# Four graph layers on 8 cores: the last layer's attention is built transposed, its rows are normalized in the sums of the hops, and x3 of six pairs is turned by blocks and DMA

## The chip, the cores and the metric

One Trainium2 chip, all 8 cores. Each core works on 8 pairs of graphs by itself; no data passes between cores. The metric is the device time of the slowest core in microseconds, as the median of several executions; in one further execution the hardware profiler recorded the core that ended last.

## The reference, cut to what matters

There are 128 graphs of 128 nodes with 256 features, and an adjacency per graph. Four layers follow each other; each is added to its input and normalized over the features. The change is in the fourth (and in how its input x3 comes to TensorE).

```python
x = layernorm(x + L0(x, adj))           # mean over neighbours, then relu
x = layernorm(x + L1(x, adj, mask))     # softmax over a graph's nodes
x = layernorm(x + L2(x, adj))           # two hypergraph convolutions; its result is x3
# L3, with X = x3 and A = adj:
Xw = X @ Wv + bv
sj, si = Xw @ aw[:256], Xw @ aw[256:]
e = leaky_relu(sj[None, :] + si[:, None] + ab, 0.2)
alpha = A * exp(e)
T = alpha / (alpha.sum(-1, keepdims=True) + 1e-12)
H = 0; Xk = X
for k in range(3):
    H = H + Xk @ Wk[k] + bk[k]
    Xk = T @ Xk
x = layernorm(x + relu(H))
```

The kernel evaluates H from the inside: T (T (X Wk[2]) + X Wk[1]) + X Wk[0] + the biases. "xw2" is X Wk[2], "hop" is the inner sum of hop one, "hop zero" is the outer sum.

## The kernel before

A core's 8 pairs (2 graphs each, so a tile of 128 nodes x 512) go through the layers as named tasks, such as hop_one:3 (task and pair). Which task stands where on each engine is written out in five strings, PE_ORDER, DVE_ORDER, ACT_ORDER, POOL_ORDER and SP_ORDER (SP issues every DMA); PE_ORDER also names one of 8 PSUM banks for each task. An engine does its tasks strictly in that order and waits on semaphores for the task that makes its input and for the reader that frees its buffer or bank. SBUF buffers are shared units too, with their own strings (UNIT_...).

A float32 product is done as three products of rounded parts, hi x hi, hi x lo and lo x hi (`three`, L722 to L724), so each matrix that TensorE reads is first split: "round" writes hi (mostly ACT), "split" or "lower" writes what is left (DVE or POOL). All pairs interleave, with early pairs ahead. The last product of layer 2 is convolve:7 (pair 7); after it the core has only layer 3 to do, and this last stretch is where the change sits.

Layer 3 of a pair before: flip_x3 turns x3 on TensorE (L742, four transposes), round_x3T (ACT) and split_x3T (DVE) split it. hop_two_a and hop_two_b make xw2 and the two scores of each node, bias_scores (L1375), round_xw2 and split_xw2 follow. spread_scores, sum_edges, exp_edges (ACT), weigh_edges (DVE, L1389, multiplies by adj and sums the rows), invert_rows (L1395), norm_rows (ACT, L1153) make T; flip_edges (TensorE, L949) turns it, round_edgesT and split_edgesT split it. hop_one (12 products by weights and 6 over edges into one bank) is split by round_hop and split_hop; hop_zero adds two bias products (L967), 12 by weights and 6 over edges. sum_out (L1419), stats_out (L1254), moments_out (L1262), root_out (POOL, L656 to L661), make_out (ACT) and store end a pair. Pair 7 ends one graph at a time: zero_a and zero_b (L977 is their bias product), sum_a and sum_b (L1403 to L1405), root_a and root_b (L673, L674), make_a and make_b (L1278), store_a and store_b (L548).

## Time and profile before

| what | value |
|---|---|
| median of 3 runs | 212.52 us (212.36 to 213.32) |
| the profiled execution | 213.9 us |
| its span on core 5, the slowest | 212.1 us (other cores 209.4 to 211.0) |
| busy on core 5: PE, DVE, ACT, POOL | 199.6, 152.8, 145.1, 123.5 us |

Busy time is the union of an engine's instructions; the span runs from the first to the last instruction of the core, and the execution's own time is 1.8 us longer than it. In the views, a chain is followed back from the last instruction, at each step to what released it; an engine line with "<-" names what it waited for.

### The profile page before, as it was taken

How to read it: one execution, taken by the hardware profiler on the slowest of the kernel's cores; microseconds unless marked ns; L12 is line 12 of the kernel's file. 1: busy time of each engine (PE TensorE's matmuls, PEld its weight loads, DVE VectorE, ACT ScalarE, POOL GpSimd, SP SyncE). 2: the span in 40 equal slices, each digit the busy share in tenths (PEclk: the TensorE clock that was granted, in tenths of full speed). 3: DMA queues.
4: the chain of work that ended last, by engine and by line, in shares of the span. 5: the costliest groups of instructions: out<-in, count | busy, mean ns of one | idle time of the engine just before them, and what ended most of it. 6: DMA issues, size and time to landing. Idle time of an engine off the chain costs nothing.

```text
span 212.1 us, 4755 instructions; the slowest of 8 cores (209.4 to 212.1 us)
## 1 busy us (share of the span) xinstructions
PE 199.6 (94%) x1536; PEld 192.2 (91%) x1536; DVE 152.8 (72%) x518; ACT 145.1 (68%) x330; POOL 123.5 (58%) x233
## 2 busy tenths in 40 slices
PE   4399999999999999999999999999999999999980
PEld 4299999999899997999898999899999999999980
DVE  1225688658539576999799999996997883695472
ACT  4448889998984587767647494983479886554332
POOL 3175989999899999365546546945384020031343
PEclk9959999999999999999999999999999999999996
DMA  5999876327320000000000000000000011002113
GB/s 119 257 244 336 223 216 169 105 59 258 112 72 5 0 2 3 0 0 3 2 0 5 0 0 0 5 25 5 11 14 3 25 53 51 28 3 99 49 53 148
DMA packets 10261, 14.62 MB, mean 69 GB/s; under 512 B 1398, under 2 KB 5884, under 8 KB 10236
## 3 DMA queue, kind: packets, MB, share of 16 engines
q1 hardware_dynamic: 10236, 14.31, 22.8%
q8 instruction: 13, 0.21, 0.4%
q14 instruction: 12, 0.10, 0.2%
HBM read 12.21 MB, written 2.10 MB: 67 GB/s over the span
## 4 chain that ended last, share of the span: by engine, by line
PE 91%; DMA 4%; DVE 1%; POOL 1%; issue 0%; SPq 0%; POOLq 0%; ACT 0%
PE bank L722 24%; PE bank L723 24%; PE bank L724 24%; DMA xT_in<-in_nodes_t 4%; PE bank L742 3%; PE bank L838 3%; PE bank L879 3%; PE bank L898 3%; PE bank L869 2%; PE bank L949 1%; PE bank L942 1%; PE bank L752 1%; PE bank L967 1%; PE bank L761 0%; PE bank L772 0%
## 5 line engine op out<-in xcount | busy, mean ns | idle before, releaser
L722 PE MATMUL bank<-w_hi,units_split 128*128 128x256 f32 (+1 forms) x160 | 51.4, 321 | 3.1 <-DVE units_split L1412 3.1
L723 PE MATMUL bank<-w_lo,units_split 128*128 128x256 f32 (+1 forms) x160 | 49.8, 311 | 0.0
L724 PE MATMUL bank<-w_hi,units_split 128*128 128x256 f32 (+1 forms) x160 | 49.8, 311 | 0.0
L1239 DVE TENSOR_TENSOR units_split<-bank,units_split 128x512 fp32r<-128x512 f32 x40 | 26.8, 682 | 12.4 <-ACT units_split L1040 9.8
L722 PEld LDWEIGHTS bank<-w_hi,units_split 128*128 128x128 f32 x160 | 31.4, 196 | 4.4 <-issue 3.3
L724 PEld LDWEIGHTS bank<-w_hi,units_split 128*128 128x128 f32 x160 | 31.3, 195 | 1.4
L723 PEld LDWEIGHTS bank<-w_lo,units_split 128*128 128x128 f32 x160 | 31.3, 196 | 1.1
L656 POOL TENSOR_TENSOR mean_minus<-moments,minus_one 128x2 f32<-128x2 f32 x31 | 6.1, 198 | 41.1 <-DVE moments L1262 41.0
L1050 ACT ACTIVATE units_middle<-units_middle,offset,rstd 128x256 f32<-128x256 f32 x48 | 26.1, 595 | 5.5 <-POOL offset L661 5.3
L1040 ACT ACTIVATE units_split<-bank 128x512 fp32r<-128x512 f32 x40 | 23.6, 599 | 8.6 <-PE bank L724 6.9
L658 POOL TENSOR_TENSOR rstd<-variance_eps,minus_half 128x2 f32<-128x2 f32 x39 | 27.1, 694 | 3.1
L1254 DVE BATCH_NORM_STATS2 stats<-units_middle 128x6 f32<-128x256 f32 x48 | 17.6, 412 | 2.0 <-POOL units_middle L682 1.8
L722 PE MATMUL bank<-units_split,units_split_half 128*128 128x256 f32 x64 | 18.5, 289 | 0.0
L722 PE MATMUL bank<-wk_hi,units_split 128*128 128x256 f32 x64 | 18.1, 283 | 0.0
L724 PE MATMUL bank<-wk_hi,units_split 128*128 128x256 f32 x64 | 18.1, 282 | 0.0
L723 PE MATMUL bank<-units_split,units_split_half 128*128 128x256 f32 x64 | 18.0, 282 | 0.0
L723 PE MATMUL bank<-wk_lo,units_split 128*128 128x256 f32 x64 | 18.0, 281 | 0.0
L724 PE MATMUL bank<-units_split,units_split_half 128*128 128x256 f32 x64 | 18.0, 281 | 0.0
L634 POOL TENSOR_TENSOR units_split<-units_middle,units_split 128x512 fp32r<-128x512 f32 x8 | 10.4, 1306 | 6.7 <-ACT units_split L1059 6.5
L1349 DVE SCALAR_TENSOR_TENSOR units_wide<-bank,dn_col,b_all 128x512 f32<-128x512 f32 x16 | 11.6, 742 | 2.0 <-PE bank L724 2.0
L1050 ACT ACTIVATE y_out<-y_out,offset,rstd 128x256 f32<-128x256 f32 x14 | 7.6, 597 | 7.8 <-POOL offset L661 7.8
L1126 ACT ACTIVATE units_split<-bank 128x512 fp32r<-128x512 f32 x16 | 9.0, 594 | 5.4 <-PE bank L898 5.3
(165 smaller groups left out, 613.5 us busy)
## 6 DMA issues: line engine op xcount, KB each, us to landing
xT_in<-in_nodes_t SPq DMA_DIRECT2D x8, 256.0 KB, 8.1
x_in<-in_nodes SPq DMA_DIRECT2D x8, 256.0 KB, 3.8
out<-y_out SPq DMA_DIRECT2D x7, 256.0 KB, 2.0
adjT_in<-in_nodes_t SPq DMA_DIRECT2D x8, 128.0 KB, 7.7
adj_in<-in_nodes_t SPq DMA_DIRECT2D x8, 128.0 KB, 6.2
masks_in<-in_nodes SPq DMA_DIRECT2D x8, 128.0 KB, 4.0
units_wide<-in_w SPq DMA_DIRECT2D x2, 512.0 KB, 4.0
adj_c<-in_nodes_t SPq DMA_DIRECT2D x8, 128.0 KB, 2.3
```

The lines of the kernel that those rows point to most:

```text
L634: pool.tensor_tensor(flat(of(lo, t)), flat(of(full, t)), flat(of(hi, t)).bitcast(F32), ALU.subtract).then_inc(S[task], 1)
L658: last = pool.tensor_tensor(rstd[:, norm, t.pair], variance_eps[:, norm, t.pair], minus_half[:], ALU.pow)
L722: pe.matmul(dst, rows[0], columns[0], start=start, stop=False)
L723: pe.matmul(dst, rows[0], columns[1], start=False, stop=False)
L724: return pe.matmul(dst, rows[1], columns[0], start=False, stop=stop)
L742: last = pe.transpose(bank[:, at:at + P], src[:, b, c * P:(c + 1) * P], ident[:, :])
L1040: act.activation(as_row(of(dst, t)), bank_of(source, t)[:, 0:width], ACT.Copy)\
L1050: last = act.activation(x, x, ACT.Identity, bias=offset[:, norm, t.pair, b:b + 1], scale=rstd[:, norm, t.pair, b:b + 1])
L1126: act.activation(flat(of(hT_hi[b], t)), bank_of(source, t)[:, :], ACT.Copy).then_inc(S[task], 1)
L1239: dve.tensor_tensor(as_row(of(lo, t)), bank_of(source, t)[:, 0:width], as_row(of(hi, t)).bitcast(F32), ALU.subtract)\
L1254: last = dve.bn_stats(stats[:, norm, t.pair, b], of(NORMED[norm], t)[:, b])
L1349: dve.scalar_tensor_tensor(of(hidden, t)[:, b], bank_of(product, t)[:, :], dn_col[:, t.pair, b:b + 1], b1_all[:], ALU.mult, ALU.add).then_ ...
```

## The change

Layer 3's attention is built the other way round, so that what stands on the partitions is the summed index: spread_scores and sum_edges swap their score columns, and adj_c is loaded from the transposed adjacency. The transposes flip_edges and the scaling norm_rows go. weigh_edges becomes a plain product on POOL, round_edges (ACT) and lower_edges (POOL) split it. The rows are not normalized before the product: xw2 has two further columns (ones in hi, zeros in lo), so gather_one_a and gather_one_b (128x258) deliver the row sums with the product; invert_rows inverts them, and sum_one (hop one) and sum_out, sum_a, sum_b (hop zero) multiply by the inverse as they add. hop_one and hop_zero are left with their 12 products by weights each; copy_one (ACT) brings hop_one out of PSUM, round_hop and lower_hop (POOL) split the sum. The 16 bias products become one make_bias, kept in SBUF by copy_bias, and bias_zero (DVE) adds it. For pairs 1 to 6 x3 is not turned on TensorE: block_x3 (DVE) transposes 32x32 blocks, send_x3 writes them to DRAM in one DMA of 256 KB, and fetch_x3 reads them back in four DMAs that put the blocks in place; round_x3T reads SBUF there, and lower_x3T (POOL) takes the place of split_x3T. Pairs 0 and 7 are turned as before. The five orders, the units and the banks are planned anew, the front loads too (adjT:0, adjT:1, wb, xT:0, wa instead of wa, adjT:0, xT:0, wb).

```diff
 def load_adj_c(t):
...
-    sp.dma_start(flat(slot(adj_c, t)), nodes_t[t.pair][:, ADJ:ADJ + PAIR * N]).then_inc(adj_c_loaded[t.pair % len(adj_c_loaded)], 16)
+    sp.dma_start(flat(slot(adj_c, t)), nodes_t[t.pair][:, ADJT:ADJT + PAIR * N]).then_inc(adj_c_loaded[t.pair % len(adj_c_loaded)], 16)
...
+def send(name):
...
+        sp.wait_ge(S["block_" + name], count("block_" + name, t.pair))
+        there = scratch[name][BY_BLOCKS[name].index(t.pair)]
+        sp.dma_start(there.rearrange("p b c k i -> p (b c k i)"), as_row(of(blocks[name], t)))\
+            .then_inc(sent[name][BY_BLOCKS[name].index(t.pair) % 2], 16)
...
+def fetch(name):
...
+        n = BY_BLOCKS[name].index(t.pair)
+        free(sp, name + "T_turned", t)
+        wait_sent(sp, name, t.pair)
+        there = scratch[name][n]
+        for k in range(4):
+            sp.dma_start(of(turned[name], t)[32 * k:32 * k + 32].rearrange("j b c (a i) -> j (b c) a i", i=32),
+                         there[:, :, :, k].rearrange("(a j) b c i -> j (b c) a i", a=4)).then_inc(fetched[name][n % 2], 16)
...
+def weigh_edges(t):
...
+    pool.tensor_tensor(flat(of(edge, t)), flat(of(edge, t)), flat(slot(adj_c, t)), ALU.mult).then_inc(S["weigh_edges"], 1)
...
+def lower_hop(t):
+    pool.wait_ge(S["round_hop"], t.done())
+    pool.tensor_tensor(flat(of(hop_lo, t)), flat(of(hop_whole, t)), flat(of(hop_hi, t)).bitcast(F32), ALU.subtract)\
+        .then_inc(S["lower_hop"], 1)
...
-def flip_edges(t):
...
-        last = pe.transpose(bank[:, b * P:(b + 1) * P], of(transition, t)[:, b], ident[:, :])
...
+def gather_one(b, task):
...
+        pe.wait_ge(S["lower_edges"], t.done())
...
+        three(bank[:, 0:F + 2], (of(edgesT_hi, t)[:, b], of(edgesT_lo, t)[:, b]), (of(xw2_hi, t)[:, b], of(xw2_lo, t)[:, b]),
+              True, True).then_inc(S[task], 1)
...
 def hop_one(t):
...
-        by_weights(bank, t, b, x3T_hi, x3T_lo, wk_hi, wk_lo, FC, stop=False)
-        last = over_edges(bank, t, b, edgesT_hi, edgesT_lo, xw2_hi, xw2_lo, start=False)
...
+        last = by_weights(bank, t, b, x3T_hi, x3T_lo, wk_hi, wk_lo, FC)
...
+def gather_zero(t):
...
+    pe.wait_ge(S["lower_hop"], t.done())
...
+        last = over_edges(bank, t, b, edgesT_hi, edgesT_lo, hop_hi, hop_lo)
...
 def hop_zero(t):
...
-        pe.matmul(halves(bank)[:, b], bias_pick[:], bias_rows[:], start=True, stop=False)
-        by_weights(bank, t, b, x3T_hi, x3T_lo, wk_hi, wk_lo, 0, start=False, stop=False)
-        last = over_edges(bank, t, b, edgesT_hi, edgesT_lo, hop_hi, hop_lo, start=False)
...
+        last = by_weights(bank, t, b, x3T_hi, x3T_lo, wk_hi, wk_lo, 0)
...
-def norm_rows(t):
...
-        last = act.activation(of(transition, t)[:, b], of(edge, t)[:, b], ACT.Copy, scale=row_inv[:, t.pair, b:b + 1])
...
+def round_edges(t):
+    act.wait_ge(S["weigh_edges"], t.done())
...
+    act.activation(flat(of(edgesT_hi, t)), flat(of(edge, t)), ACT.Copy).then_inc(S["round_edgesT"], 1)
+def copy_one(t):
+    act.wait_ge(S["hop_one"], t.done())
...
+    act.activation(flat(of(hop_whole, t)), bank_of("hop_one", t)[:, :], ACT.Copy).then_inc(S["copy_one"], 1)
...
+def block(name):
...
+        dve.wait_ge(S["make_" + name], t.done())
...
+        dve.transpose(as_row(of(blocks[name], t)), flat(of(NORMED[{"x1": N_X1, "x3": N_X3}[name]], t)))\
+            .then_inc(S["block_" + name], 1)
...
-def weigh_edges(t):
...
-        last = dve.tensor_tensor_reduce(of(edge, t)[:, b], of(edge, t)[:, b], slot(adj_c, t)[:, b], 1.0, EPS_EDGES,
-                                        ALU.mult, ALU.add, row_sum[:, t.pair, b:b + 1])
...
 def invert_rows(t):
-    dve.wait_ge(S["weigh_edges"], t.done())
+    dve.wait_ge(S["gather_one_a"], count("gather_one_a", t.pair))
+    dve.wait_ge(S["gather_one_b"], count("gather_one_b", t.pair))
+    dve.tensor_scalar(row_sum[:, t.pair, 0:1], bank_of("gather_one_a", t)[:, F:F + 1], EPS_EDGES, None, ALU.add)
+    next_step(dve.tensor_scalar(row_sum[:, t.pair, 1:2], bank_of("gather_one_b", t)[:, F:F + 1], EPS_EDGES, None, ALU.add))
     dve.reciprocal(row_inv[:, t.pair], row_sum[:, t.pair]).then_inc(S["invert_rows"], 1)
+def sum_one(t):
...
+    for b, gathered in enumerate(("gather_one_a", "gather_one_b")):
+        hop = of(hop_whole, t)[:, b]
+        last = dve.scalar_tensor_tensor(hop, bank_of(gathered, t)[:, 0:F], row_inv[:, t.pair, b:b + 1], hop, ALU.mult, ALU.add)
...
+def bias_zero(t):
+    dve.wait_ge(S["hop_zero"], t.done())
...
+    dve.tensor_tensor(of(y_out, t), halves(bank_of("hop_zero", t)), bias_all[:].unsqueeze(1).broadcast_to([P, PAIR, F]), ALU.add)\
+        .then_inc(S["bias_zero"], 1)
+def sum_out(t):
+    dve.wait_ge(S["gather_zero"], count("gather_zero", t.pair))
+    dve.wait_ge(S["bias_zero"], t.done())
...
+        y = of(y_out, t)[:, b]
+        last = dve.scalar_tensor_tensor(y, halves(bank_of("gather_zero", t))[:, b], row_inv[:, t.pair, b:b + 1], y, ALU.mult, ALU.add)
+    next_step(last)
+    dve.scalar_tensor_tensor(flat(of(y_out, t)), flat(of(y_out, t)), 0.0, flat(of(x3, t)), ALU.max, ALU.add).then_inc(S["sum_out"], 1)
 def sum_graph(b, task, product):
...
+        dve.wait_ge(S["bias_zero"], t.done())
         y = of(y_out, t)[:, b]
-        next_step(dve.scalar_tensor_tensor(y, bank_of(product, t)[:, 0:F], 0.0, of(x3, t)[:, b], ALU.max, ALU.add))
+        next_step(dve.scalar_tensor_tensor(y, bank_of(product, t)[:, 0:F], row_inv[:, t.pair, b:b + 1], y, ALU.mult, ALU.add))
+        next_step(dve.scalar_tensor_tensor(y, y, 0.0, of(x3, t)[:, b], ALU.max, ALU.add))
...
-def sum_out(t):
-    dve.wait_ge(S["hop_zero"], t.done())
...
-    dve.scalar_tensor_tensor(flat(of(y_out, t)), bank_of("hop_zero", t)[:, :], 0.0, flat(of(x3, t)),
-                             ALU.max, ALU.add).then_inc(S["sum_out"], 1)
```

Three places show how the orders move. The first is DVE in the middle of the last stretch. Before, invert_rows:3 (L1395), split_xw2:4 (L1381), sum_out:0 (L1419), stats_out:0 (L1254), split_edgesT:2 and :3 (L1239) and moments_out:0 (L1262) stood there:

```order
L1395 RECIPROCAL row_inv<-row_sum 128x2 [waits weigh_edges_done]
L1381 TENSOR_TENSOR units_split<-bank,units_split 128x256 [waits round_xw2_done]
L1381 TENSOR_TENSOR units_split<-bank,units_split 128x256
L1419 SCALAR_TENSOR_TENSOR y_out<-bank,units_middle 128x512 [waits hop_zero_done]
L1254 BN_STATS stats<-y_out 128x6 [waits sum_out_done]
L1254 BN_STATS stats<-y_out 128x6
L1239 TENSOR_TENSOR units_split_half<-bank,units_split_half 128x256 [waits round_edgesT_done] x2
L1262 BN_AGGR moments<-stats 128x2 [waits statistics_taken]
L1262 BN_AGGR moments<-stats 128x2
```

In the changed kernel this stretch of DVE holds invert_rows:3 (L1518 to L1520), sum_one:3 (L1527), bias_zero:3 (L1539), split_x3T:7 (L1361), bias_scores:5 (L1505) and sum_out:2 (L1547, L1549):

```order
L1518 TENSOR_SCALAR row_sum<-bank 128x1 [waits hops_gathered]
L1519 TENSOR_SCALAR row_sum<-bank 128x1
L1520 RECIPROCAL row_inv<-row_sum 128x2 [waits dve_steps]
L1527 SCALAR_TENSOR_TENSOR units_middle<-bank,row_inv,units_middle 128x256 [waits copy_one_done,invert_rows_done]
L1527 SCALAR_TENSOR_TENSOR units_middle<-bank,row_inv,units_middle 128x256
L1539 TENSOR_TENSOR y_out<-bank,bias_all 128x512 [waits weights_finished,hop_zero_done]
L1361 TENSOR_TENSOR units_split<-bank,units_split 128x512 [waits turned_rounded]
L1505 TENSOR_TENSOR scores<-bank,score_bias 128x2 [waits hop_two_b_done,hop_two_a_done]
L1505 TENSOR_TENSOR scores<-bank,score_bias 128x2
L1547 SCALAR_TENSOR_TENSOR y_out<-bank,row_inv,y_out 128x256 [waits bias_zero_done,hops_gathered]
L1547 SCALAR_TENSOR_TENSOR y_out<-bank,row_inv,y_out 128x256
L1549 SCALAR_TENSOR_TENSOR y_out<-y_out,units_middle 128x512 [waits dve_steps]
```

The edge work has left DVE, and sums with three instructions stand where one did; split_x3T:7 stands in the row ahead of bias_scores:5 and waits for ACT's round_x3T:7 (turned_rounded). The second place is ACT at the same time. Before, this was norm_rows:3 (L1153), sum_edges:4 (L1141), round_edgesT:2 and :3 (L1040, 128x256) with exp_edges:4 (L1147) between them, round_x3T:7 (L1040, 128x512) and norm_rows:4; the three round tasks read banks that TensorE's transposes had filled:

```order
L1153 ACTIVATE units_narrow<-units_narrow,row_inv 128x128 [waits reduce_w_done,invert_rows_done]
L1153 ACTIVATE units_narrow<-units_narrow,row_inv 128x128
L1141 ACTIVATE units_narrow<-bank,scores 128x128 [waits reduce_w_done,spread_scores_done]
L1141 ACTIVATE units_narrow<-bank,scores 128x128
L1040 ACTIVATE units_split_half<-bank 128x256 [waits convolve_done,flip_edges_done]
L1147 ACTIVATE units_narrow<-units_narrow 128x256 [waits sum_edges_done]
L1040 ACTIVATE units_split_half<-bank 128x256 [waits convolve_done,flip_edges_done]
L1040 ACTIVATE units_split<-bank 128x512 [waits hop_one_done,flip_x3_done]
L1153 ACTIVATE units_narrow<-units_narrow,row_inv 128x128 [waits reduce_w_done,invert_rows_done]
L1153 ACTIVATE units_narrow<-units_narrow,row_inv 128x128
```

Now it is round_hop:2 (L1175), copy_one:4 (L1276), round_edgesT:4 (L1270), round_x3T:6 and round_x3T:7 (L1168), round_hop:3 and round_xw2:5 (L1252):

```order
L1175 ACTIVATE units_split<-units_middle 128x512 [waits project_done,sum_one_done]
L1276 ACTIVATE units_middle<-bank 128x512 [waits turned_lowered,hop_one_done]
L1270 ACTIVATE units_split_half<-units_narrow 128x256 [waits convolve_done,weigh_edges_done]
L1168 ACTIVATE units_split<-units_middle 128x512 [waits convolve_done,x3_fetched1]
L1168 ACTIVATE units_split<-bank 128x512 [waits convolve_done,nodes_flipped]
L1175 ACTIVATE units_split<-units_middle 128x512 [waits convolve_done,sum_one_done]
L1252 ACTIVATE xw_parts<-bank 128x256 [waits hops_gathered,zeroed,bias_scores_done]
L1252 ACTIVATE xw_parts<-bank 128x256
```

Three of the rows now wait for other engines than TensorE: round_hop for DVE's sum_one, round_edgesT for POOL's weigh_edges, and round_x3T:6 for a fetch (x3_fetched1). The third place is SP in layer 3. Before, only loads of adj_c (L539) and stores (L543, L548) stood there:

```order
L539 DMA adj_c<-in_nodes_t 128x256 [waits weigh_edges_done] x5
L543 DMA out<-y_out 128x512 [waits make_out_done]
L539 DMA adj_c<-in_nodes_t 128x256 [waits weigh_edges_done]
L543 DMA out<-y_out 128x512 [waits make_out_done] x4
L548 DMA out<-y_out 128x256 [waits last_made]
L543 DMA out<-y_out 128x512 [waits make_out_done] x2
```

Now sends (L587) and fetches (L598, four issues each) stand between them; the rows are adj_c:3, send_x3:4, fetch_x3:4, send_x3:5 and :6, adj_c:4, fetch_x3:5, adj_c:5, store:0, fetch_x3:6, adj_c:6 and :7:

```order
L577 DMA adj_c<-in_nodes_t 128x256 [waits weigh_edges_done]
L587 DMA x_turned<-units_middle 128x512 [waits turned_split]
L598 DMA units_middle<-x_turned 32x16x32 [waits x3_sent1,sum_x3_done]
L598 DMA units_middle<-x_turned 32x16x32 x3
L587 DMA x_turned<-units_middle 128x512 [waits turned_split] x2
L577 DMA adj_c<-in_nodes_t 128x256 [waits weigh_edges_done]
L598 DMA units_middle<-x_turned 32x16x32 [waits x3_sent0,turned_lowered]
L598 DMA units_middle<-x_turned 32x16x32 x3
L577 DMA adj_c<-in_nodes_t 128x256 [waits weigh_edges_done]
L581 DMA out<-y_out 128x512 [waits make_out_done]
L598 DMA units_middle<-x_turned 32x16x32 [waits x3_sent1,x3_sent0]
L598 DMA units_middle<-x_turned 32x16x32 x3
L577 DMA adj_c<-in_nodes_t 128x256 [waits weigh_edges_done] x2
```

Each fetch waits for its send to have landed and for the buffer it writes; fetch_x3:5 waits for POOL's lower_x3T:4 (turned_lowered), and adj_c:4 stands behind send_x3:6, and store:0 between adj_c:5 and fetch_x3:6.

## Rows read from the trace of the kernel before

**Rows 1.** The page: engines' busy time, and the last chain by engine.

```profile
PE 199.6 (94%) x1536; PEld 192.2 (91%) x1536; DVE 152.8 (72%) x518; ACT 145.1 (68%) x330; POOL 123.5 (58%) x233
...
PE 91%; DMA 4%; DVE 1%; POOL 1%; issue 0%; SPq 0%; POOLq 0%; ACT 0%
```

**Rows 2.** Windows of core 5: busy us of each engine, (x) its instructions.

```profile
16.60:90.00 73.40, 73.18 (x582) 70.53 (x582) 51.46 (x197) 60.75 (x141) 63.52 (x96) 1.00 0.37 110
90.00:158.10 68.10, 68.10 (x510) 64.25 (x509) 62.27 (x181) 44.74 (x92) 39.81 (x77) 1.00 0.02 5
158.10:205.90 47.80, 47.80 (x404) 47.40 (x402) 33.18 (x118) 29.94 (x79) 11.29 (x36) 1.00 0.11 40
205.90:212.10 6.20, 0.08 (x1) 0.00 (x0) 2.31 (x9) 2.18 (x4) 2.11 (x7) 0.66 0.34 127
```

**Rows 3.** The chain, three stretches: start us, us, what.

```profile
81.91 0.44 PE bank L742 x4
...
141.66 0.22 PE bank L949 x2
...
186.27 0.12 PE bank L967
```

**Rows 4.** Timeline of DVE: start us, us, what, [idle before].

```profile
147.38 0.23 DVE L1375 TENSOR_TENSOR scores<-bank,score_bias 128x2 f32<-128x2 f32 x2 [1.28 <-PE bank L724]
147.56 0.88 DVE L1367 SCALAR_TENSOR_TENSOR units_middle<-bank,dn_col,units_middle 128x256 f32<-128x256 f32 x2
148.35 0.74 DVE L1381 TENSOR_TENSOR units_split<-bank,units_split 128x256 fp32r<-128x256 f32 x2
149.01 0.74 DVE L1254 BATCH_NORM_STATS2 stats<-units_middle 128x6 f32<-128x256 f32 x2
149.67 0.86 DVE L1367 SCALAR_TENSOR_TENSOR units_middle<-bank,dn_col,units_middle 128x256 f32<-128x256 f32 x2
...
187.89 0.68 DVE L1419 SCALAR_TENSOR_TENSOR y_out<-bank,units_middle 128x512 f32<-128x512 f32 x1
188.49 0.24 DVE L1262 BATCH_NORM_AGGREGATE moments<-stats 128x2 f32<-128x6 f32 x2
188.64 0.26 DVE L1389 CUSTOM_DVE_ANT_0 units_narrow<-units_narrow,adj_c 128x128 f32<-128x128 f32 x1
```

**Rows 5.** Groups by line: count, busy us, mean ns, idle before.

```profile
L658 POOL TENSOR_TENSOR rstd<-variance_eps,minus_half 128x2 f32<-128x2 f32 x39 | 27.1, 694 | 3.1
...
L1040 ACT ACTIVATE units_split<-bank 128x512 fp32r<-128x512 f32 x40 | 23.6, 599 | 8.6 <-PE bank L724 6.9 <-PE bank L879 1.5
...
L634 POOL TENSOR_TENSOR units_split<-units_middle,units_split 128x512 fp32r<-128x512 f32 x8 | 10.4, 1306 | 6.7 <-ACT units_split L1059 6.5
```

**Rows 6.** Timeline of the tail, all engines.

```profile
205.70 0.28 PE L724 MATMUL bank<-units_split,units_split_half 128*128 128x256 f32 x1
...
206.80 0.42 DVE L1403 SCALAR_TENSOR_TENSOR y_out<-bank,units_middle 128x256 f32<-128x256 f32 x1
...
207.25 0.43 DVE L1404 BATCH_NORM_STATS2 stats<-y_out 128x6 f32<-128x256 f32 x1
...
207.72 0.18 DVE L1405 BATCH_NORM_AGGREGATE moments<-stats 128x2 f32<-128x6 f32 x1
...
208.94 0.41 DVE L1278 TENSOR_SCALAR y_out<-y_out,moments,rstd 128x256 f32<-128x256 f32 x1 [1.04 <-POOL rstd L674]
209.66 0.43 SPq L548 DMA_DIRECT2D out<-y_out  x1
```

**Rows 7.** DMA queue in 180.9 to 184, 191.5 to 194.5, and all.

```profile
q1 hardware_dynamic: 144, 0.13, 12.6%
q1 hardware_dynamic: 147, 0.27, 23.1%
...
q1 hardware_dynamic: 10236, 14.31, 22.8%
...
adj_c<-in_nodes_t SPq DMA_DIRECT2D x8, 128.0 KB, 2.3
```

465 lines of the change are left out of this document (270 added, 195 removed).

## The prediction

> **What bounds the kernel now.** I read the page first. PE is busy 199.6 of 212.1 us, and the chain that ended last is PE for 91% of its length [rows 1]. The windows say where that holds: from 16.6 us on PE has no idle time in any stretch up to 205.9, and then comes a tail of 6.2 us without PE [rows 2]. The reader should look at the other engines in the same rows: in the last stretch (158.1 to 205.9, which I call the last stage; convolve:7 ends at its start, C below) DVE is busy 33.2 of 47.8 us, ACT 29.9, POOL 11.3. So before the change PE bounds the last stage, DVE has 14.6 us to spare there, and POOL has 36. The tail is a serial chain [rows 6]: the last product starts at 205.70, and behind it go the sum, statistics, root and scaling of the last graph, to a store issued at 209.66.
>
> **What PE loses.** Six x3 flips of four transposes at 0.44, eight edge flips of two at 0.22, and 15 of 16 bias products at 0.12 [rows 3] are 2.6 + 1.8 + 1.8 = 6.2, say 6.1 us. The products by weights and over edges stay as many; the gathers are two columns wider of 256, which I take as nothing (0.05 us for all). If PE still bounded everything, the profiled span would fall to 206.0.
>
> **What moves on PE.** Ahead of convolve:7 now stand hop_one:1 (12 products), hop_two_a:2 and hop_two_a:3 (12) and make_bias, 25 at 0.12 = 3.0 us; two x3 flips and two edge flips have gone from there, 1.3 us. C therefore comes 1.7 us later (159.8), and PE's work behind it is 47.8 - 6.1 - 1.7 = 40.0 us. I cost the earlier stages at no new stall: DVE's load there is exchanged about evenly (block_x3, invert_rows and sum_one:0 come, edge sums and splits of x3 go), and DVE has 21.9 and 5.8 us idle in the two stretches ahead of C [rows 2]. If that cover is missing, each us of wait costs a us; that is in the third rival. The front loads are put in another order: xT:0 has 128 KB more ahead of it, while mixer:0 and mixer:1 can run before it. I take 0 with 0.5 either way.
>
> **What DVE gets in the last stage.** Here the plan is turned over, and I add it by start-to-start times [rows 4]: a pair of 256-wide sums with a column 0.79 (147.56 to 148.35), a pair of splits 0.66, a pair of statistics 0.66, one 512-wide operation 0.60, two small ones 0.18 or 0.15. From C the order lists, up to sum_one:7:
>
> - stats 7 x 0.66 = 4.6; moments 8 x 0.15 = 1.2; bias_scores 6 x 0.18 = 1.1; split_xw2 6 x 0.66 = 4.0
> - invert_rows 7 x 0.45 = 3.1 (three small instructions of 0.15; two small ones took 0.15 to 0.18 together, the end-to-start wait between them takes the rest)
> - sum_one 7 x 0.79 = 5.5; bias_zero 7 x 0.62 = 4.3; sum_out 6 x (0.79 + 0.60 + 0.14 for its wait on itself) = 9.2
> - block_x3 2 x 0.60 = 1.2, split_x3T:7 0.6
>
> These are 34.8 us. sum_x3:7 (0.8) and the statistics of x3:6 with their neighbours (0.85) stand among them: 36.5. block_x3 has no row; 0.60 is that of any 512-wide operation here, and 0.15 more or less per block would be 0.3 us.
>
> To this come the waits that I find by following the orders of the four engines. The largest is at split_x3T:7: round_x3T:7 stands on ACT behind round_edgesT:4, which waits for POOL's weigh_edges:4, which stands behind lower_x3T:5, a 512-wide subtraction of 1.3 us [rows 5]; that costs DVE 1.5 us by the times at which the four orders bring each task up. split_xw2:4 waits 0.8 behind ACT's make_out:0, and smaller ones come to 1.4. Together 3.7 us, between 0 and twice that. So sum_one:7 ends at C + 40.2.
>
> Behind it DVE has sum_out:6, stats, bias_zero:7 and moments (3.05), and the last products go another way meanwhile: round_hop:7 0.6 (an ACT copy of 512), lower_hop:7 1.3 [rows 5], zero_a and zero_b 0.8, done at C + 42.9, while DVE is free at C + 43.2. Here PE waits for the others, 2.1 us from its 40.0. Then sum_a and sum_b, each two sums, statistics and moments, 3 x 0.45 + 0.18 = 1.53 [rows 6]: 46.3. From the last moments to make_b 1.04 (207.90 to 208.94), make_b 0.41, from there to the end 2.75 [rows 6]: C + 50.55.
>
> Before, the end was at C + 54.0. The stage gets 3.45 shorter, and C 1.7 later: 1.75 less; with the roundings of so many terms I take 1.6. The span goes from 212.1 to 210.5. The profiled execution took 213.9, 1.8 more than its span and 1.4 above the median of 212.52; taking 1.6 from the median gives **210.9 us**. What PE gains, DVE does not let through: PE's 6.1 us become 1.6.
>
> **POOL and ACT.** In the last stage POOL receives weigh_edges and lower_edges (256 wide, a little over half of 1.3 each: 14 at 0.7 are 9.8), seven lower_hop and three lower_x3T (13.1): 23 us beside 11.3. Its roots (a root's longest step 0.69 [rows 5]) now stand behind them. It has 36 to spare, so POOL makes waits of order, not of load. ACT exchanges norm_rows for copy_one and is unchanged within 1.5 us.
>
> **The fetch.** A pair's x3 now takes block_x3, a send of 256 KB, four fetches in pieces of 128 bytes (2048 pieces, 128 for each DMA engine) and round_x3T. No row has a piece that small. From two loads alone on the queue, 12.6% of 16 engines over 3.1 us in 144 packets are 43 ns for 1 KB, and 23.1% over 3.0 us in 147 are 75 ns for 2 KB [rows 7]; the line through both gives 15 ns for 128 bytes, 1.9 us for 128 pieces. With 1.9 us of fixed time (adj_c lands after 2.3, of which its packets take 0.4) and issues of 0.43 that overlap, a fetch takes 4 us. If a small piece is no cheaper than the 1 KB of the nearest row, 128 x 43 ns are 5.5 us and the fetch 7.4. The far end is the mean of the whole queue, 22.8% over 212.1 us in 10236 packets, 76 ns: 9.7 us, and 11.6 with the fixed time. I take 4, because the two rows show that a packet costs less as it gets smaller. From its issue fetch_x3:4 has about 5 us until ACT comes to round_x3T:4, so 4 us is hidden. The Trainium skill speaks against this step: the page "VectorE: DVE Perf Modes", section "The three transpose paths", calls a plain DMA that transposes by access-pattern strides 19 times slower than the transposing path when the destination's innermost stride is large. Here the innermost run is 32 contiguous floats on both sides, so its condition isn't met. The page "DMA: Bandwidth & Descriptors", section "Specifications", wants at least 512 bytes for line rate and says that smaller pieces are read, modified and written; by that rule the second rival below would hold, and no trace of before can show it.
>
> **Rivals.**
> - *No gaps on DVE.* If the 3.7 us of waits are not there, sum_one:7 ends at C + 36.5 and the last store at C + 46.85. C is 1.7 later, so this is 54.0 - 46.85 - 1.7 = 5.45 less: 207.1. For it: in the stretch ahead of C, DVE worked 91% of the time and PE all of it [rows 2], so two engines can be nearly full together. Against it: that PE had work of other layers to turn to there, and here four engines hand each pair on. Chance 0.20.
> - *Slow pieces (slower than before).* If a 128-byte piece takes 76 ns, ACT stands at round_x3T:4 from C + 6.6 to about C + 13.4, hop_two_a:4 is 5 us late on PE, and fetch 5 and 6, which stand on SP behind lower_x3T:4 with adj_c:4 and store:0 between them, delay weigh_edges again by 1 to 6: with the 5 us, 217 to 222. It decides from a fetch of more than 5 us, and the forecast's gain is gone at 6.6; at 7.4 the time is 213.3. Chance 0.10.
> - *More waits among the four.* A tight round goes PE, DVE (sum_one), ACT (round_hop), POOL (lower_hop), PE for each pair, and each is in program order. If the gaps double, 3.7 more: 214.6; the case covers 212 to 215.5. For it: PE has 40.0 us of work in a stage of 43, so little is left to run in a wait's place. Against it: I found no wait over 1.5 us in the orders. Chance 0.30.
>
> **How the numbers follow.** The forecast has 0.38 (209.5 to 212), and 0.02 are left for a still larger gain. What a measurement of this kernel can't tell from no change is 0.5%, 1.06 us: 211.5 to 213.6. Of the forecast 0.28 lies below that and 0.10 inside; the first rival is below; of the third 0.14 inside and 0.16 above; the second is above. So faster 0.50, same 0.24, slower 0.26. The range from 207.0 to 215.5 leaves out slow pieces and the ends of the other rivals, 0.19. The likeliest case alone spans 209.5 to 212.
>
> **What the profile will show.** C near 159.8 if the earlier stages hold; DVE's busy time in the last stage above 38 of 46 us, with PE waiting for lower_hop or splits, its idle time 4 to 7 us there where it had none; 40 transposes by `flip` where there are 64 (32 of them for x1); fetches landing within about 4 us of their issue. If PE stays without idle time to its end near 200, the first rival is right. If ACT's round_turned waits for a DMA in more than 1 us each, the second. The forecast is wrong if C is late by more than 1 us against 159.8, or if DVE's gaps differ from 3.7 by more than 1.5.

## The result, and the profile after

The change makes the kernel slower: 218.25 us (median of 4 runs, 218.07 to 219.74) against 212.51 us for the kernel before on the same chip, a ratio of 1.027 (95% interval 1.024 to 1.030). The forecast was 210.9 and its range ended at 215.5. Some executions of any of these kernels run some per cent longer at a lower granted clock; the ratios here leave them out.

The page of the changed kernel's slowest core, engines and last chain, against [rows 1]:

```profile
PE 195.9 (91%) x1481; PEld 187.5 (87%) x1481; DVE 163.8 (76%) x527; ACT 145.4 (67%) x322; POOL 153.8 (71%) x265
...
PE 60%; DVE 14%; POOL 8%; issue 7%; DMA 4%; ACT 3%; SPq 1%; POOLq 0%; ACTq 0%; DVEq 0%
```

TensorE has 55 instructions less and is busy 3.7 us less, but the last chain, 91% PE before, is now 60% PE: it goes through every engine, and 7% of it are waits with no releaser shown. Where PE waits is told by the windows of that core, cut at the start of sum_x3:7 (the first work of VectorE after convolve:7, so one us after the C of the prediction), against [rows 2]:

```profile
16.60:90.00 73.40, 72.42 (x579) 69.97 (x578) 52.09 (x192) 60.10 (x136) 62.77 (x100) 1.00 0.40 103
90.00:163.40 73.40, 69.75 (x514) 65.13 (x514) 60.64 (x163) 43.21 (x85) 45.83 (x79) 1.00 0.13 30
163.40:207.40 44.00, 40.70 (x323) 39.86 (x321) 38.21 (x123) 30.28 (x71) 32.06 (x56) 0.96 0.28 73
207.40:216.30 8.90, 0.94 (x6) 0.77 (x6) 5.53 (x16) 1.09 (x2) 2.99 (x8) 0.61 0.24 88
```

In the second row PE, without any idle time there before, is idle 3.65 us; in the third it is idle 3.3 us. The second is the surprise: it lies ahead of convolve:7, where the prediction had put no new stall. C stands at about 162.5 us on this core, where the prediction had 159.8 and took more than 1 us beyond that for a sign that it is wrong. The waits of the same core from 120 us on (engine, line and releaser; us in total, times, longest) name the cause:

```profile
POOL units_split L700 <- ACT units_split L1168: 14.8, 6, 5.6
ACT units_split L1168 <- DMA units_middle<-x_turned: 9.6, 6, 3.6
PEld bank L809 <- issue: 6.4, 5, 2.5
```

L1168 is round_x3T, L700 is lower_x3T. ACT waits for the fetch in all six pairs, and POOL stands behind ACT. The timeline of pair 1 shows how this comes to PE:

```profile
125.90 0.69 DVE L1408 STREAM_TRANSPOSE units_middle<-units_middle 128x512 f32<-128x512 f32 x1
126.62 0.33 SPq L587 DMA_DIRECT2D x_turned<-units_middle  x1
129.96 2.71 SPq L598 DMA_DIRECT2D units_middle<-x_turned  x4
...
136.63 0.63 ACT L1168 ACTIVATE units_split<-units_middle 128x512 fp32r<-128x512 f32 x1 [3.65 <-DMA units_middle<-x_turned]
137.34 1.30 POOL L700 TENSOR_TENSOR units_split<-units_middle,units_split 128x512 fp32r<-128x512 f32 x1 [3.48 <-ACT units_split L1168]
138.64 0.74 POOL L711 TENSOR_TENSOR units_split_half<-units_narrow,units_split_half 128x256 fp32r<-128x256 f32 x1
...
140.67 1.27 POOL L694 TENSOR_TENSOR units_split<-units_middle,units_split 128x512 fp32r<-128x512 f32 x1
...
142.04 0.36 PE L809 MATMUL bank<-units_split,units_split_half 128*128 128x256 f32 x1 [2.34 <-issue]
```

The block is made, sent, and fetched by four DMAs whose issues alone take 2.71 us. The data are used 6.67 us after the first issue; ACT had come to them after 3.02 us and waits 3.65. lower_x3T:1 is late with it, and behind it in POOL's order stands the split of projected:4 (L694, at 140.67), for which PE's convolve:4 waits 2.34 us. So the fetch of one pair's x3 stops another pair's product, in another layer, through POOL's program order. Pair 3 does the same to convolve:5 with the other 1.30 us of the second row:

```profile
157.22 0.36 PE L809 MATMUL bank<-units_split,units_split_half 128*128 128x256 f32 x1 [1.30 <-issue]
```

ACT's waits of 3.65 and 2.78 us in these two pairs arrive at PE as 2.34 and 1.30, so the first 1.3 to 1.5 us of each cost nothing there.

How long ACT could do without the fetch is read from two rows of a pair, issue and use. Pairs 3 and 4 of the same core:

```profile
148.81 2.72 SPq L598 DMA_DIRECT2D units_middle<-x_turned  x4
...
153.90 0.63 ACT L1168 ACTIVATE units_split<-units_middle 128x512 fp32r<-128x512 f32 x1 [2.78 <-DMA units_middle<-x_turned]
...
169.45 0.63 ACT L1168 ACTIVATE units_split<-units_middle 128x512 fp32r<-128x512 f32 x1 [0.42 <-DMA units_middle<-x_turned]
```

Pair 3 had a cover of 153.90 - 2.78 - 148.81 = 2.3 us. Pair 4, issued at 164.27, had 4.8; pairs 2, 5 and 6, taken in the same way, 4.95, 4.6 and 4.8. Part of the short covers is a late issue: the fetch of pair 3 left 1.4 us after its send had landed, when lower_x3T:2 freed the buffer that it writes, and lower_x3T:2 had itself waited for the fetch of pair 2; that of pair 1 left 1.1 us after its send had landed, when a sum_x3 freed its buffer. So a late fetch can shorten the cover of the next. Below, "a fetch" is the time from the first issue of a pair to its last landing, as a mean over 6 pairs and 8 cores of the records; here it is 5.56 us. The pieces themselves are not slow. From 129.96 to 137 us the queue (packets, MB, share of 16 engines) shows

```profile
q1 hardware_dynamic: 2251, 0.39, 35.0%
```

which is 0.35 x 16 x 7.04 us / 2251 = 17.5 ns a packet in the mean. Among them are 126 packets of 1 KB from other transfers; the 2048 of 128 bytes took 13.1 ns each in the trace, and the forecast had 15. The DMA engines are idle for two thirds of a fetch.

One cost comes on top late in the core. After PE's waits of 0.27 and 1.40 us at 182 to 184.8 its granted clock falls:

```profile
184.70:189.00 4.30, 4.21 (x23) 4.24 (x24) 2.83 (x11) 1.99 (x6) 3.58 (x7) 0.60 0.09 31
189.00:196.00 7.00, 7.00 (x60) 6.94 (x60) 6.64 (x24) 6.04 (x16) 4.22 (x5) 1.00 0.10 39
```

Products (timeline of PE)

```profile
185.94 0.42 PE L809 MATMUL bank<-w_two_hi,units_split 128*128 128x258 f32 x1
186.16 0.42 PE L810 MATMUL bank<-w_two_lo,units_split 128*128 128x258 f32 x1
```

follow each other there at 0.22 us instead of 0.12, so most of this stretch is at 1.2 GHz; 23 products at 0.12 would have taken 2.8 us, so 1.4 us are lost. This is one core's case: core 1 waited 0.36, 0.26 and 1.73 us at the same place and kept its clock at 1.00.

### The profile page after: what moved, and what is told of

Its sections match the earlier page's. It is cut to its first block, busy times and chain, and to the rows that moved or that the text cites. A ratio compares the mean times of both kernels' runs of the same rounds, so it can differ in the third digit from the quotient of the medians.

```text
span 216.3 us, 4760 instructions; the slowest of 8 cores (211.1 to 216.3 us)
## 1 busy us (share of the span) xinstructions
PE 195.9 (91%) x1481; PEld 187.5 (87%) x1481; DVE 163.8 (76%) x527; ACT 145.4 (67%) x322; POOL 153.8 (71%) x265
## 4 chain that ended last, share of the span: by engine, by line
PE 60%; DVE 14%; POOL 8%; issue 7%; DMA 4%; ACT 3%; SPq 1%; POOLq 0%; ACTq 0%; DVEq 0%
PE bank L809 16%; PE bank L810 15%; PE bank L811 15%; PE bank L971 3%; PE bank L990 3%; PE bank L930 2%; DMA adj_in<-in_nodes_t 2%; POOL units_split L684 2%; DVE stats L1376 2%; DMA units_middle<-x_turned 2%; PE bank L794 2%; DVE y_out L1547 2%; DVE y_out L1539 2%; PE bank L829 1%; DVE y_out L1549 1%
## 5 line engine op out<-in xcount | busy, mean ns | idle before, releaser
L809 PEld LDWEIGHTS bank<-w_hi,units_split 128*128 128x128 f32 x160 | 30.9, 193 | 3.4 <-DVE w_lo L1323 2.1
L811 PEld LDWEIGHTS bank<-w_hi,units_split 128*128 128x128 f32 x160 | 30.9, 193 | 1.4
L740 POOL TENSOR_TENSOR rstd<-variance_eps,minus_half 128x2 f32<-128x2 f32 x39 | 27.8, 713 | 3.1
L1361 DVE TENSOR_TENSOR units_split<-bank,units_split 128x512 fp32r<-128x512 f32 x26 | 17.6, 681 | 9.8 <-ACT units_split L1141 3.7
L809 PE MATMUL bank<-units_split,units_split_half 128*128 128x256 f32 x48 | 14.2, 297 | 5.5 <-issue 3.6
L700 POOL TENSOR_TENSOR units_split<-units_middle,units_split 128x512 fp32r<-128x512 f32 x6 | 7.7, 1290 | 14.8 <-ACT units_split L1168 14.8
L1175 ACT ACTIVATE units_split<-units_middle 128x512 fp32r<-128x512 f32 x16 | 10.0, 626 | 7.2 <-DVE units_middle L1527 3.9
L809 PEld LDWEIGHTS bank<-units_split,units_split_half 128*128 128x128 f32 x48 | 9.1, 189 | 6.5 <-issue 6.4
L810 PE MATMUL bank<-units_split,units_split_half 128*128 128x256 f32 x48 | 13.5, 282 | 0.0
L811 PE MATMUL bank<-units_split,units_split_half 128*128 128x256 f32 x48 | 13.5, 282 | 0.0
L716 POOL TENSOR_TENSOR units_split<-units_middle,units_split 128x512 fp32r<-128x512 f32 x8 | 10.3, 1284 | 2.7 <-ACT units_split L1175 2.6
```

Source lines behind the costliest of these rows:

```text
L700: pool.tensor_tensor(of(lo, t), of(turned[name], t).rearrange("p b c n -> p c b n"), of(hi, t).bitcast(F32), ALU.subtract)\
L716: pool.tensor_tensor(flat(of(hop_lo, t)), flat(of(hop_whole, t)), flat(of(hop_hi, t)).bitcast(F32), ALU.subtract)\
L740: last = pool.tensor_tensor(rstd[:, norm, t.pair], variance_eps[:, norm, t.pair], minus_half[:], ALU.pow)
L809: pe.matmul(dst, rows[0], columns[0], start=start, stop=False)
L810: pe.matmul(dst, rows[0], columns[1], start=False, stop=False)
L811: return pe.matmul(dst, rows[1], columns[0], start=False, stop=stop)
```

## The experiments

All runs were made on other chips, five in all, each beside the kernel before (213.3 to 213.9 us there). In one_fetch, four_rows, no_dma and one_small the blocks of x3 are left in the wrong places, so their output is not the reference's and only their times count. Two columns split a core's time at the start of sum_x3:7, as medians over the 8 cores of one profiled run. The row of before is that of the first chip, whose median core took 210.75 us; on the other chips it took 210.0 to 210.4.

| run | x3 by DMA: sends; fetches of a pair | a fetch, us | start of sum_x3:7 | from there to the end | ratio (95%) |
|---|---|---|---|---|---|
| before | none | | 157.6 | 53.1 | 1 |
| changed kernel | 1; 4 of 512 x 128 B | 5.56 | 163.2 | 51.4 | 1.027 (1.024 to 1.030) |
| one_fetch_again | 1; 1 of 128 x 2 KB | 3.39 | 158.5 | 50.5 | 0.997 (0.994 to 1.001) |
| four_rows | 1; 4 of 32 x 2 KB | 4.17 | 159.6 | 50.0 | 1.000 (0.996 to 1.004) |
| no_dma | none | | 159.5 | 50.7 | 0.998 (0.995 to 1.001) |
| pieces_512 | 1; 4 of 128 x 512 B | 4.51 | 160.2 | 52.3 | 1.012 (1.007 to 1.017) |
| wide_pieces | 4; 1 of 512 x 512 B | 3.79 | 159.5 | 51.0 | 1.009 (1.006 to 1.013) |
| rows_by_send | 4; 1 of 128 x 2 KB | 3.47 | 159.3 | 51.6 | 1.004 (1.000 to 1.008) |
| one_small | 1; 1 of 2048 x 128 B | 4.76 | 161.0 | 51.4 | one run, 217.47 us |
| eight_fetches | 1; 8 of 256 x 128 B | 7.99 | 171.9 | 59.2 | 1.102 (1.098 to 1.107) |
| flips_again | none | | 159.3 | 52.5 | 1.007 (1.004 to 1.010) |
| other_order | as changed | 5.58 | 161.5 | 51.2 | 1.012 (1.009 to 1.016) |
| long_cover | as changed | 5.49 | 161.9 | 54.3 | 1.031 (1.025 to 1.037) |
| other_order_wide | as wide_pieces | 3.22 | 163.4 | 52.2 | 1.026 (1.019 to 1.032) |
| flips_1_3 | as changed, 4 pairs | 5.59 | 160.7 | 52.0 | 1.011 (1.007 to 1.015) |
| flips_1_3_rows | as rows_by_send, 4 pairs | 3.48 | 160.1 | 50.8 | 1.003 (1.000 to 1.006) |
| flips_1_2_3_rows | as rows_by_send, 3 pairs | 4.20 | 161.0 | 51.7 | 1.009 (1.005 to 1.012) |

**The fetch shortened or taken out.** In one_fetch one DMA carries the same bytes:

```diff
-                    for k in range(4):
-                        sp.dma_start(of(turned[name], t)[32 * k:32 * k + 32].rearrange("j b c (a i) -> j (b c) a i", i=32),
-                                     there[:, :, :, k].rearrange("(a j) b c i -> j (b c) a i", a=4)).then_inc(fetched[name][n % 2], 16)
+                    sp.dma_start(as_row(of(turned[name], t)), there.rearrange("p b c k i -> p (b c k i)")).then_inc(fetched[name][n % 2], 16)
```

> The changed kernel with one edit: a pair's four fetches in pieces of 128 bytes become one DMA of 256 KB in rows of 2 KB. The blocks then stay where the send put them, so x3 of pairs 1 to 6 enters layer 3 with its 32x32 blocks in the wrong places; every other instruction, order and wait is as in the changed kernel. In the changed kernel a fetch takes 5.1 to 6.7 us from its first issue to its last landing, ACT's round_x3T waits for it in all six pairs (9.6 us together on the slowest core), and the time is 218.25. Theory 1, the length of the fetch: a row-wise fetch should land like a send or a store, in 2.0 to 2.2 us, some 3.5 us earlier per pair, so ACT's waits for fetches fall from 9.6 to under 2 us and the time falls to 209 to 212, by the forecast's own sum. Theory 2, the hand-over among four engines in their new orders (sum_one, round_hop, lower_hop, gather) costs the time, and the fetch waits stand in other waits' shade: the time stays at 215 or above.

In four_rows there are four again, but with whole rows, `as_row(of(turned[name], t)[32 * k:32 * k + 32])` from the same rows of the scratch memory:

> The changed kernel with one edit: the four fetches stay four, each of 32 partitions, but in rows of 2 KB instead of pieces of 128 bytes (blocks left in the wrong places, as in the run with one fetch). It parts the two costs of the fetch. Theory 1a, the small pieces: each issue takes 0.63 us on SP instead of the 0.33 of other DMAs, and a landing comes 2.0 to 4.0 us after it, because of the 512 pieces; with rows the issue falls to 0.33 and the fetch to about 3 x 0.33 + 2.1 = 3.1 us, and the time comes within 1 us of the run with one fetch. Theory 1b, the number of DMAs on one queue: the four still follow each other at 0.65 us or more and the fetch takes 4.5 us or more; the time lies 2 to 5 us above the run with one fetch.

In no_dma, ACT and POOL read the blocks where VectorE writes them:

```diff
-                    wait_fetched(act, name, t.pair)
-                    return of(turned[name], t).rearrange("p b c n -> p c b n")
+                    act.wait_ge(S["block_" + name], count("block_" + name, t.pair))
+                    return near(t).rearrange("p b c n -> p c b n")
```

> The changed kernel without send and fetch: round_x3T and lower_x3T read the blocks where block_x3 wrote them (blocks left in the wrong places, as in the run with one fetch), and these buffers are held until lower_x3T, so DVE's block_x3 can wait for POOL in places. It takes away the send's 2.2 us as well. Theory 1: the round trip through DRAM is what is late, so without it ACT never waits for it and the time is that of the forecast or less, 208 to 211. If the time is no lower than with one fetch, the 4 to 5 us of send and row-wise fetch are hidden, and only what the small pieces add is on the path. Theory 2: 215 or above here too.

Measured: one_fetch left no ratio (one execution took 210.81 us and three took 214.25 to 214.47; its fetches took 2.5 to 6.2 us) and was timed again; four_rows came out at 1.000 with fetches of 4.17, no_dma at 0.998. Theory 2, that the hand-over of a pair between four engines is the cause, asked for 215 or more in all three and falls: with the hand-over in place the loss is gone. Theory 1 got the direction, but not the gain that it had said: no_dma took 213.46 us where 208 to 211 was expected. In no_dma every core shows the same idle time of PE (0.4, 1.15 and 0.35 us); VectorE waits there for lower_x3T of an earlier pair, which now holds the blocks (1.42 and 0.94 us on core 2), so it isn't a clean zero. The second timing of one_fetch:

> The same kernel as one_fetch (one DMA of 128 rows of 2 KB fetches a pair, the blocks left in the wrong places within x3 turned, so not the reference's output), timed in five rounds, since the first run left no ratio. Theory 1 (the length of the fetch is the whole of the miss): the forecast's gain appears, ratio 0.985 to 0.995 to before, 83 to 84.5 us from the first product of x3:0 to the end on cores whose fetches take up to 3.5 us, 85 to 86.5 on cores where pair 5 or 6 takes 5 or more. Theory 3 (the rest of the change does not pay even with quick fetches, as flips_again with its 1.007 suggests): 1.000 or more.

Measured 0.997 (0.994 to 1.001). Its cores, spans and clocks, tell more than the ratio:

```profile
core 2: 211.8 us, clock 0.966
...
core 5: 208.8 us, clock 0.976
core 6: 206.8 us, clock 0.983
```

The median core takes 209.0 us in this execution, where it took 210.75 in the profiled one of before: 1.75 us less, the size of the forecast's 1.6. That is one execution of each, on two chips. Over all executions behind the ratio the median core took 209.6 us, beside 210.1 for the kernel before on the same chip: 0.6 less (0.3 less in four_rows, and no less in no_dma). So a gain of 1.6 is not shown by any of these runs. The slowest core is 2, whose pair 6 was fetched in 5.9 us (3.6 on core 6); ACT waits for it and PE loses 1.85 us and then clock at 180 us, and the metric is the slowest core.

**Pieces or DMAs.** Four kernels move the same bytes in other pieces. pieces_512 and wide_pieces let VectorE write the blocks in the order k, c, b, so that four blocks for one row lie side by side:

```diff
-                    dve.transpose(as_row(of(blocks[name], t)), flat(of(NORMED[{"x1": N_X1, "x3": N_X3}[name]], t)))\
-                        .then_inc(S["block_" + name], 1)
+                    for b in range(PAIR):
+                        last = dve.transpose(of(blocks["x3"], t)[:, :, :, b].rearrange("p k c i -> p c k i"),
+                                             of(x3, t)[:, b].rearrange("p (c k i) -> p c k i", c=FC, k=4))
+                    last.then_inc(S["block_" + name], 1)
...
+                        sp.dma_start(of(turned[name], t)[32 * k:32 * k + 32].rearrange("j a e i -> j a (e i)"),
+                                     there[:, k].rearrange("(a j) x -> j a x", a=4)).then_inc(fetched[name][n % 2], 16)
```

> The output stays the reference's. VectorE writes the blocks of one pair so that the four blocks which go to one row lie side by side (two instructions of half the columns in place of one), so that the fetch stays four DMAs but of 128 pieces of 512 bytes instead of 512 pieces of 128. Theory 1 (the number of pieces sets the length of a fetch, and the wait for it is what the forecast missed): issues fall from 0.56-1.10 us towards the 0.33-0.42 of four_rows, a fetch takes 4.0 to 4.8 us instead of 5.65, ScalarE waits for it in two or three pairs only, and the time is that of four_rows, 213 to 215 us. Theory 2 (four DMAs that follow one another, whatever their pieces): a fetch stays over 5 us and the time at 217 or more. VectorE's second transposition costs about 0.1 us a pair under either.

In wide_pieces the four DMAs are sends, and one DMA fetches:

```diff
+                    for a in range(4):
+                        sp.dma_start(there[a].rearrange("k j x -> j k x"), of(blocks[name], t)[32 * a:32 * a + 32].rearrange("j k c b i -> j k (c b i)"))\
...
+                    sp.dma_start(of(turned[name], t).rearrange("q a e i -> q a (e i)"), there.rearrange("a k j x -> (k j) a x")).then_inc(fetched[name][n % 2], 16)
```

> The output stays the reference's. As pieces_512, but the four DMAs are on the send's side: four sends of 128 pieces of 512 bytes, and one fetch of 512 such pieces. Theory 1 (pieces): the fetch takes 3.0 to 3.8 us, the sends 2.5 to 3.5 instead of 2.2, so from block to landing about 6.0 to 7.0 us, as in pieces_512 (2.2 + 4.4 = 6.6) and 1 us less than in the changed kernel (2.2 + 5.65 = 7.9): 212.5 to 215 us. Theory 2 (the following of four DMAs one after another): it only moves from the fetch to the send, and the sum stays at 7.5 or more, the time at 216 or more.

one_small has the pieces of the change in one DMA:

```diff
+                    sp.dma_start(of(turned[name], t).rearrange("p b c (a i) -> p (b c) a i", i=32),
+                                 there[:, :, :, 0:1].rearrange("p b c k i -> p (b c) k i").broadcast_to([P, PAIR * FC, 4, 32])).then_inc(fetched[name][n % 2], 16)
```

> Not the reference's output: one DMA in place of four writes 2048 pieces of 128 bytes, but takes the first of the four blocks of each row four times, so the blocks' places are wrong. Only the length of the fetch is asked. Theory 1 (pieces): clearly longer than the 2.6 to 3.1 us of one_fetch; the issue was 0.3 us longer for 512 pieces than for 32, so some 1.2 us longer for 2048, and the fetch 4.0 to 4.8 us. Theory 2 (number of DMAs): as one_fetch, 2.6 to 3.3 us.

eight_fetches cuts each of the four fetches in two, `for j in (0, 16)`, with 16 rows in each:

> The output stays the reference's. The suspected cost doubled: eight DMAs of 256 pieces of 128 bytes a pair in place of four of 512, the same bytes and the same pieces. Theory 1 with DMAs that follow one another about 1.1 us apart: a fetch takes 8 to 9.5 us; by the line through the cores of the earlier runs with the changed kernel's orders (2.5 us later for each us of a mean fetch, from 89.3 at 5.6) the stretch from the first product of x3:0 to the end takes 95 to 99 us and the time is 224 to 228. If only the pieces count, and not the number of DMAs, a fetch stays at 5.6 and the time at 218. Theory 2 (hand-over): no change either.

Measured, a fetch in us by pieces and DMAs:

| DMAs | 2 KB | 512 B | 128 B |
|---|---|---|---|
| one | 3.39 | 3.79 | 4.76 |
| four | 4.17 | 4.51 | 5.56 |
| eight | | | 7.99 |

Both theories had a part: pieces of 128 bytes cost 1.4 us more than whole rows at either number of DMAs, and four DMAs 0.7 to 0.8 more than one at every piece. An issue takes 0.32 us alone with whole rows, 0.42 to 0.43 for one of four with 512 bytes or more, and 0.59 to 0.63 with 128 bytes, whether it has 2048 pieces, 512 or 256 (medians; 2.71 above for four; in four_rows

```profile
130.76 1.73 SPq L598 DMA_DIRECT2D units_middle<-x_turned  x4
```

for the same bytes). pieces_512 took 215.9 us where 213 to 215 was expected. The time missed the line of eight_fetches' expectation, 224 to 228: it was 234.87 and 236.29 us in the two executions behind its ratio. Its waits on the slowest core:

```profile
POOL units_split L701 <- ACT units_split L1169: 31.8, 6, 9.0
ACT units_split L1169 <- DMA units_middle<-x_turned: 25.8, 6, 7.0
```

In the mean of the 8 cores ACT waits 22.5 us for fetches where it waits 8.4 in the changed kernel, and from the first product of x3:0 to the end a core takes 16.6 us longer: once every pair waits, a us more of ACT's waits is a little over a us of the kernel, and a us more of a fetch is nearly six of ACT's waits (14.0 for 2.4), one a pair. The first waits are cheaper. In four_rows ACT waits 3.2 us in the mean, seven of the eight cores have no more than 0.03 us of idle time on PE from 90 us to sum_x3:7, and the time is that of before. wide_pieces was to reach 212.5 to 215 us and took 215.26: its fetch is quick (3.79 us in the mean), but its four sends take 3.3 us to land where one send takes 2.2, and over its executions the median core took 1.7 us longer than that of before on the same chip. A last version scatters with the sends, so that a fetch has whole rows and the output is right. Its edit against wide_pieces:

```diff
-                        sp.dma_start(there[a].rearrange("k j x -> j k x"), of(blocks[name], t)[32 * a:32 * a + 32].rearrange("j k c b i -> j k (c b i)"))\
+                        sp.dma_start(there[:, :, a].rearrange("k j x -> j k x"), of(blocks[name], t)[32 * a:32 * a + 32].rearrange("j k c b i -> j k (c b i)"))\
...
+                    sp.dma_start(as_row(of(turned[name], t)), there.rearrange("k j a x -> (k j) (a x)")).then_inc(fetched[name][n % 2], 16)
```

> The output stays the reference's. As wide_pieces, but the four sends scatter their 512-byte pieces so that the fetch reads 128 whole rows of 2 KB. Theory 1: the fetch takes 2.6 to 3.4 us as in one_fetch (3.8 in wide_pieces), the sends what they took there; so 0.5 to 1 us less a pair than wide_pieces, 84 to 84.8 us from the first product of x3:0 to the end, and a ratio to before of 0.995 to 1.004 where wide_pieces had 1.009. Theory 2 or 3: as wide_pieces or slower.

Measured 1.004 with fetches of 3.47 us: as expected, and no gain. Its fetch is as quick as that of one_fetch_again, but its median core took 1.3 us longer than that of before, where one_fetch_again's took 0.6 less on the same chip. Its four sends take 3.35 us to land, so from the first send to the last landing a pair takes 7.5 us (7.1 in one_fetch_again, 9.2 in the changed kernel). How much of the difference the sends make, and how much the halved transpositions, was not parted.

**The cover of each pair.** flips_1_3 gives TensorE back the two pairs that had the short covers:

```diff
-BY_BLOCKS = dict(x1=(), x3=(1, 2, 3, 4, 5, 6))
+BY_BLOCKS = dict(x1=(), x3=(2, 4, 5, 6))
```

with flip_x3:1 and flip_x3:3 in PE's order and split_x3T:1 and :3 in VectorE's.

> The output stays the reference's. Only x3 of pairs 1 and 3 is turned by TensorE again (8 transposes, and a split on VectorE in place of the block), with the four fetches as they are for pairs 2, 4, 5 and 6; all else is the changed kernel. In its trace ScalarE came to the fetch of pair 1 3.0 us after its first issue and to that of pair 3 2.3 us after, but to the other four 4.6 to 4.95 us after, and 6.4 of its 9.6 us of waits were those two. Theory 1 (a fetch costs what it takes beyond the cover of its own pair): the start of sum_x3:7 comes back from 163.2 to 159.5 to 160.7 us, waits of 0.4 to 1.2 us are left in up to four pairs, and the ratio is 1.000 to 1.012 where the change had 1.027. Theory 2 (the fetches cost by their number, wherever they stand): a third of the loss goes, ratio 1.018 or more.

Measured 1.011, within theory 1. On its slowest core the windows and the waits show

```profile
90.00:161.00 71.00, 70.99 (x530) 66.74 (x530) 61.71 (x170) 45.32 (x89) 42.93 (x75) 1.00 0.06 14
```

and

```profile
ACT units_split L1168 <- DMA units_middle<-x_turned: 2.2, 2, 1.1
```

PE is without idle time again ahead of convolve:7, though the fetches of the other pairs are as long as ever (5.59 us), and ACT waits 2.2 us instead of 9.6. Eight transposes take back three fifths of the loss, where a third was to come back if the number of fetches decided: it is the pair's own cover that decides.

Two more kernels put the sends and the fetch of rows_by_send to this, and then flip pair 2 as well:

> The output stays the reference's. flips_1_3 together with the sends and the one fetch of rows_by_send (3.5 us) for pairs 2, 4, 5 and 6. Theory 1: no fetch is longer than its pair's cover of 4.6 us except on a core where pair 6 takes 5, so what is left is the forecast's sum with 0.9 us of flips put back on PE: ratio 0.992 to 1.000, as one_fetch_again (0.997) but with the right output. If it is over 1.003, the rest of the change does not pay.

> The output stays the reference's. As flips_1_3_rows, with pair 2 turned by TensorE too, so that no fetch stands ahead of convolve:7. Theory 1: pair 2 had a cover of 4.95 us and its fetch takes 3.5, so nothing is gained by it and its 0.44 us on PE are lost: 0.994 to 1.002, within 0.004 of flips_1_3_rows.

Measured 1.003 and 1.009; both expectations missed. With ACT's waits down to 1.0 us in the mean of the cores, the rest of the change pays nothing that can be measured. That the second is slower than the first by 0.005 was outside the 0.004 expected: the fetches that it keeps are longer (4.20 us against 3.48), ACT waits 2.0 us for them, and why they are longer is open.

**Other orders.** Four kernels had the engines' orders rewritten. In flips_again all x3 flips are back; in the others the work stays as it is in the changed kernel or in wide_pieces. One place of ACT's order in other_order:

```diff
-sum_edges:0 exp_edges:0 round_x3T:1 make_x3:2 round_edgesT:0
+sum_edges:0 exp_edges:0 make_x3:2 round_x3T:1 round_edgesT:0
```

> The output stays the reference's. Only the x3 part of the change is taken back: all eight pairs of x3 are turned by TensorE again (24 transposes more), there is no block, send or fetch; the transposed attention, the rows normalized in the hops' sums and the biases stay. The engines' orders around these tasks are adapted, since flips stand in PE's order again. Theory 1 (the forecast's sum was right apart from the fetch): PE gets 2.6 of its 6.2 us back, nothing waits for a transfer, from the first product of x3:0 to the end it takes 83.5 to 85.0 us on every core (85.6 to 85.9 before), and the ratio to before is 0.990 to 0.998. Theory 2 (the hand-over between four engines in the transposed attention costs the time): as slow as with the fetches, 88 us or more, and 216 us or more.

> The output stays the reference's. The changed kernel with nothing but the engines' orders rewritten, so that other work stands where ScalarE and TensorE waited for the fetches, arranged for a fetch of up to 5.7 us; sends and fetches are as they were. Theory 1: the fetches still take 4.8 to 6.7 us, but the waits for them shrink to those of the slowest fetches (under 3 us on a core instead of 9.6), so from the first product of x3:0 to the end it takes 83 to 85 us, 86 or 87 on a core whose fetches take 6 us and more; ratio to before 0.99 to 1.005. Theory 2 (not the place of the waits but the DMAs' traffic itself slows the cores): 88 us or more as in the changed kernel, ratio 1.02 or more.

> The output stays the reference's. As other_order, but the orders are arranged for a fetch of up to 6.2 us, at the cost of PE's best order. Theory 1: hardly any core waits for a fetch, so cores agree within 1 us from the first product of x3:0 to the end, at 84.5 to 86; ratio 0.995 to 1.003. Against other_order: slower on cores with quick fetches, quicker on those with slow ones. Theory 2: 88 us or more.

> The output stays the reference's. other_order together with wide_pieces (four sends of 128 pieces of 512 bytes and one fetch of 512 such pieces, two transpositions of half the width on VectorE). Theory 1: the fetch takes 2.8 to 4.6 us and the orders cover 5.7, so no wait for a fetch is left on most cores: 82.5 to 84.5 us from the first product of x3:0 to the end, and a ratio to before of 0.985 to 0.995, faster than both kernels. Theory 2 (traffic or hand-over): as wide_pieces or slower, 85 us or more and a ratio of 1.005 or more.

All four missed. other_order did shorten the waits, to

```profile
ACT units_split L1169 <- DMA units_middle<-x_turned: 7.3, 4, 2.8
```

on its slowest core (3.9 on core 2) and half of the loss went, but its sum_x3:7 starts 3.9 us later than before; long_cover and other_order_wide lost by their orders more than a fetch could give back. ACT waits there 0.2 us for fetches in the mean of the cores, and not at all, so the waits have gone without the time coming back; what in these orders costs it was not settled. flips_again is slower than before by 0.7% without any send or fetch. Its last stage on the slowest core:

```profile
161.70:202.00 40.30, 40.23 (x335) 39.77 (x334) 35.65 (x118) 27.79 (x68) 28.21 (x50) 1.00 0.12 41
202.00:213.20 11.20, 1.89 (x10) 1.42 (x8) 8.08 (x22) 3.80 (x7) 5.48 (x13) 0.62 0.25 94
```

PE is busy nearly to 202 and then a tail of 11.2 us follows, with one wait of 2.21 for lower_hop:7; before, the tail behind PE's work was 6.2 us [rows 2]. PE is busy 2.6 us less in all (197.0 against 199.6) and idle 3.2 us more in the tail (11.20 - 1.89 against 6.20 - 0.08), so the longer tail takes all that PE was spared.

## Why the prediction was wrong

The step that failed is that of the fetch: "a fetch takes 4 us", and "From its issue fetch_x3:4 has about 5 us until ACT comes to round_x3T:4, so 4 us is hidden".

- **Its size.** 5.56 us, not 4. The line through the rows for 1 and 2 KB [rows 7] was good for the packets (13.1 ns against 15). What it left out is that small pieces and four DMAs each add to a fetch (1.4 and 0.8 us in the table of pieces), though the DMA engines stand idle meanwhile; "issues of 0.43 that overlap" were 0.63 each and ended 2.7 us after the first.
- **Its cover.** The 5 us were right for pair 4 (4.8 measured), and were taken for all. Pairs 1 and 3 had 3.0 and 2.3 us, so ACT would have waited there even for a fetch of 4 us. PE would hardly have: fetches of 4.17 us in four_rows left it next to no idle time ahead of sum_x3:7. It took both, the longer fetch and the shorter cover; flips_1_3 shows the part of the cover, four_rows that of the length.
- **Where it costs.** "I cost the earlier stages at no new stall": this fell with it, since these two pairs stand ahead of convolve:7. In the median core the start of sum_x3:7 came 5.6 us later; the prediction had 1.7. The runs with quick fetches have 0.9 to 2.0 there, so the 1.7 of moved work itself held.
- **The last stage.** The prediction had it 3.45 us shorter; it got 1.7 shorter in the changed kernel, and 2.4 to 3.1 in one_fetch_again, no_dma and four_rows. In these three runs sum_one:7 ended 39.1 to 39.8 us after the start of sum_x3:7 in the median core, where the prediction has 39.2, and VectorE was idle 3.05 to 3.56 us in between, where it has 3.7; so its sum over VectorE's work and waits held. The stretch behind sum_one:7 took 10.8 us where it has 10.35, in each of them. In the changed kernel sum_one:7 ended after 40.4 us and VectorE was idle 4.3 (5.75 on the slowest core): that is where the waits for fetches 4 to 6, and on one core the clock, come in. VectorE's transposition took 0.69 where 0.60 was taken.
- **The sum.** 5.6 late less 1.7 shorter is 3.9 more in the median core, whose span grew by 3.6 (210.75 to 214.35), where the forecast had 1.75 less. The rest of the 5.7 us of the medians lies in the cores' spread, 2.7 us before and 5.2 after, and in the profiled execution of before, which was 1.4 us above its median.

The rival "slow pieces" named the right side and nearly the place, and its 217 to 222 us hold the result. That is partly luck: it expected 76 ns a packet and a fetch of 11.6 us, which did not come, and it put the stall at pair 4, which had a cover of 4.8 us. It took the forecast's gain as gone at a fetch of 6.6 us; with fetches of 4.17 us (four_rows) it already is. Pieces of 512 bytes saved 1.05 us of a fetch with four DMAs, and whole rows 0.34 more. The Trainium skill, "DMA: Bandwidth & Descriptors", section "Specifications", wants at least 512 bytes for line rate, and these two numbers agree with its direction; that its reason, a second reading and writing, is what costs here is not shown by any run.

## What to carry to other kernels

Take the cover of a transfer pair by pair, as the time from its issue to the moment when its reader would come to it: the shortest cover decides, not a typical one. Ask also what holds the issue back: here it was a buffer that the reader of the transfer before had to free. When an engine waits for a DMA in its program order, look at what stands behind it on that engine and on the next, since the product that stops can be in another layer. A saving on the busiest engine is worth what the tail and the second engine let through, here 0.6 of 6 us in the median core with quick fetches, and waits for transfers of 8.4 us over six pairs (at ACT, mean of the cores) turned that into a loss of 5.7.

## What the runs showed of the hardware

A fetch of 256 KB took 3.4 to 8.0 us in the mean by its form alone, with the same bytes: 0.3 to 0.4 us more for pieces of 512 bytes than for 2 KB, 1.4 for 128 bytes, 0.7 to 0.8 for four DMAs instead of one, and 2.4 for eight instead of four. Scattering by the sends moved a part of the cost to them: four sends in pieces of 512 bytes took 3.35 us to land, one send of whole rows 2.2. The issue of a DMA with pieces of 128 bytes took 0.59 us for 2048 pieces, 0.63 for 512 and 0.60 for 256, so here it did not grow with their number; with longer pieces it took 0.32 to 0.43. The same fetch differed between cores and pairs, 2.5 to 6.2 us for one DMA of whole rows, on most cores longest for pair 6. And on one core waits of 1.7 us on TensorE were followed by a stretch at 1.2 GHz that cost another 1.4 us, while a core with 2.3 us of waits at the same place kept its clock.
